# Gates packed for one transpose per pass, context matmuls in groups of four, and all engine orders remade

### What is the reference?

```python
x = x + 0.5 * ffn(layernorm(x))      # 1 shared + 8 routed experts, hidden 128
x = x + attn(layernorm(x))           # 16 heads of 16, causal window of 64 keys
x = x + 0.5 * ffn(layernorm(x))      # the same weights

# ffn
logits = einsum('btd,ed->bte', X, routing_W) + expert_bias
activation = sqrt(softplus(logits))
combine = the two largest of the 8 activations, zero elsewhere   # (tokens, 8)
hdn = silu(einsum('nd,edh->enh', Xf, rW1) + rb1)
y = einsum('enh,ehd->end', hdn, rW2) + rb2
routed = einsum('ne,end->nd', combine, y)
return silu(X @ sW1 + sb1) @ sW2 + sb2 + routed

# attn, for every head
scores = q . k over the last 64 positions * scale
ctx = softmax(scores) @ v
return ctx @ Wo
```

### What was edited?

- The gates and their copies (high part, low part, ones for the biases) fill 26 columns of 32 for each of the four token tiles instead of 58 of 128. The four tiles lie side by side, so one 128x128 transpose per pass takes the place of four, and the transposed tile `cft` is 128x128 instead of 128x512. The bias rows `b2s` and the selector `sel` get one version per token tile, zero outside its 32 rows.
- The store of the gates to DRAM is four DMAs of 8 rows of 128 instead of one of 8 rows of 512. Where TensorE spreads the gates itself (first and last pass), it takes four matmuls of 128 columns instead of one of 512.
- U takes four windows in one go, not two.
- One wait is added before aR. All lists of steps are new, and with them the idle matmuls: Z falls from 112 to 71 and Zg from 61 to 39.

```diff
-    CR = P
+    CR = 32
...
-        YB2, UG = 4, 2
+        YB2, UG = 4, 4
...
-        cft = sb("cft", [P, L], F32R)
+        cft = sb("cft", [P, P], F32R)
...
-                    sp.dma_start(gates[n % 2], cfrow).then_inc(f_g1, 16)
+                    for t in range(NT):
+                        sp.dma_start(gates[n % 2][:, t * P:(t + 1) * P], cfrow[CR * t:CR * t + E, :]).then_inc(f_g1, 16)
...
-                    nc.scalar.activation(cfrow, bank(s[0] + "C", b)[0:E, :], ACT.Copy).then_inc(f_cr, 1)
+                    nc.scalar.activation(cfrow, bank(s[0] + "C", b)[:, 0:P], ACT.Copy).then_inc(f_cr, 1)
...
-                    nc.scalar.activation(cft[:], bank(s[0] + "C", b), ACT.Copy).then_inc(f_cth, 1)
+                    nc.scalar.activation(cft[:], bank(s[0] + "C", b)[:, 0:P], ACT.Copy).then_inc(f_cth, 1)
...
+                    if 0 < b < B - 1:
+                        dve.wait_ge(f_res, 2 * nth("q", b - 1) + 2)
...
-                    for t in range(NT):
-                        mm = nc.tensor.transpose(tile[:, t * P:(t + 1) * P], cfs[:, t, :], ident[:])
-                    mm.then_inc(f_ct, 1)
+                    nc.tensor.transpose(tile[:, 0:P], cfs[:, :, :].rearrange("p t c -> p (t c)"), ident[:]).then_inc(f_ct, 1)
...
-                    nc.tensor.matmul(spread_to(m), sel[:, m:m + 1].to_broadcast([P, P]), cft[:], start=True, stop=True) \
-                        .then_inc(f_gpe, 1)
+                    for t in range(NT):
+                        mm = nc.tensor.matmul(spread_to(m)[:, t * P:(t + 1) * P], sel[:, t, m:m + 1].to_broadcast([P, P]), cft[:],
+                                              start=True, stop=True)
+                    mm.then_inc(f_gpe, 1)
...
-                            mm = nc.tensor.matmul(yb[:, t, :], cft[:, t * P:(t + 1) * P], b2s[:],
+                            mm = nc.tensor.matmul(yb[:, t, :], cft[:], b2s[:, t, :],
```

The steady round of TensorE, before and after:

```diff
-qY8-7 S1-5 U15-6 V1-5 pY0-4 S2-5 O0-6 P0-5 S3-5 pH1-4 P1-5 S4-5 pH2-4 O1-6 S5-5 pH3-4 U1-5 pH4-4 pY1-4 P2-5
-pH5-4 pH6-4 pY2-4 S6-5 P3-5 qX0-6 pY3-4 S7-5 qX1-6 pY4-4 U3-5 P4-5 qL-6 P5-5 pY5-4 S8-5 pH7-4 pY6-4 pH8-4
...
+qY8-7 U15-6 S2-5 V1-5 P0-5 O0-6 pY0-4 S3-5 P1-5 pH1-4 S4-5 pH2-4 O1-6 pH3-4 S5-5 P2-5 pH4-4 pY1-4 pH5-4 P3-5
+S6-5 pY2-4 pH6-4 U3-5 qX0-6 S7-5 qX1-6 P4-5 pY3-4 P5-5 qL-6 pH7-4 pY4-4 pH8-4 S8-5 P6-5 pY5-4 qH0-6 S9-5 pY6-4
...
```

More of the change, by code:

```diff
@@ L35 @@
+ph4-5 ex6-5 ex7-5 pgh5-4 ph5-5 qen-6 pt7-4 pgh6-4 pt8-4 ex8-5 ph6-5 pgh7-4 qt0-6 pgh8-4 qcr-6 ex9-5 ph7-5 qgh0-6
+qct-6 pN2-3 qt1-6 qt2-6 ex10-5 pxh0-3 pxh1-3 qgh1-6 qt3-6 aN2-4 qgh2-6 axh0-4 ph8-5 qt4-6 ex11-5 qgh3-6 ph9-5
+axh1-4 ph10-5 qgh4-6 pen-3 qt5-6 qh00-4 qh01-4 cth0-5 ex12-5 ph11-5 ex13-5 qt6-6 qh10-4 qgh5-6 ex14-5 ph12-5
+qgh6-6 qt7-6 qt8-6 ex15-5 qgh7-6 ph13-5 qgh8-6 pt0-3 ph14-5 qh11-4 ex0-4 ph15-5 pcr-3 pgh0-3 vh0-4 pct-3 cth1-5
+ex1-4 vh1-4 ph0-4 ex2-4 pt1-3 ex3-4
 """,
     "DVE": """
-qT-7 ri0-5 mx1-5 ctl1-6 ri1-5 vl1-5 mx2-5 aR0-6 mx3-5 ri2-5 mx4-5 ri3-5 pa1-4 pg1-4 aR1-6 pa2-4 qN1-6 pg2-4
@@ L43 @@
+vl1-5 mx4-5 pa1-4 pg1-4 ri3-5 pa2-4 aR1-6 pg2-4 qN1-6 mx5-5 pa3-4 pg3-4 pa4-4 pg4-4 ri4-5 pN1-3 mx6-5 pa5-4
+ri5-5 pg5-4 qxl0-6 pa6-4 qxl1-6 mx7-5 ri6-5 pg6-4 qLr-6 qLq-6 ri7-5 qR1-6 mx8-5 pa7-4 pg7-4 qR2-6 pa8-4 pg8-4
+mx9-5 qa0-6 ri8-5 qg0-6 ri9-5 mx10-5 pT-4 aN1-4 qa1-6 qa2-6 qg1-6 pxl0-3 qg2-6 pxl1-3 ri10-5 qa3-6 mx11-5 qg3-6
+pLr-3 qa4-6 qg4-6 axl0-4 mx12-5 ri11-5 axl1-4 pLq-3 pR1-3 qa5-6 ql00-4 ql01-4 ctl0-5 mx13-5 qg5-6 ri12-5 qa6-6
+mx14-5 ql10-4 ri13-5 qg6-6 ri14-5 qa7-6 mx15-5 pR2-3
 """,
@@ L48 @@
+pn9-5 qgl1-6 qgl2-6 pn10-5 pn11-5 qgl3-6
 """,
     "SP": """
[L50 to L51 removed]
+qsp1-7 qsp2-7 qsp3-7 qsp4-7 qsp5-7 qsp6-7 qsp7-7 QW0-5 ST00-5 ST01-5 LX-3 pG1-4 psp0-4 psp1-4 QW1-5 psp2-4 OUT-7
+psp3-4 VS-5 psp4-4 ST10-5 psp5-4 psp6-4 ST11-5 psp7-4 qG1-6 qsp0-6
 """,
@@ L61 @@
[L61 to L65, removed]
@@ new lines @@
+S0=0 pH6=1 S1=0 Z3=1 pH7=1 S2=0 pY3=1 pX0=2 S3=0 P0=0 pH8=1 P1=0 pY4=1 S4=0 pX1=2 pY5=1 P2=0 S5=0 pL=2 S6=0 P3=0
+pY6=1 P4=0 U3=0 pH0=2 S7=0 P5=0 pY7=1 S8=0 pY8=1 P6=0 Zg5=0 P7=0 S9=0 U7=0 S10=0 Zg9=1 aX0=1 aX1=1 P8=0 S11=0
+pC=2 P9=0 Q00=1 S12=0 Q01=1 pY0=2 pH1=2 S13=0 P10=0 Q10=1 S14=0 pH2=2 pH3=2 P11=0 Q11=1 P12=0 S15=0 U11=0 pY1=2
+P13=0 V0=1 S0=1 pH4=2 P14=0 pH5=2 S1=1 V1=1 S2=1 P15=0 pY2=2 U15=0 pY3=2 P0=1 S3=1 O0=0 O1=0 S4=1 pH6=2 P1=1
+pH7=2 pY4=2 P2=1 pH8=2 S5=1 qX0=0 qX1=0 P3=1 pY5=2 S6=1 qL=0 S7=1 qH0=0 P4=1 U3=1 P5=1 pY6=2 S8=1 qH1=0 P6=1
@@ new lines @@
+pt6=1 ex1=0 pt7=1 ex2=0 ph0=0 pgh5=1 pxh0=2 ex3=0 ph1=0 pgh6=1 pt8=1 pxh1=2 ex4=0 pgh7=1 ph2=0 ex5=0 ph3=0
+pgh8=1 ex6=0 ph4=0 pt0=2 ex7=0 ph5=0 ex8=0 ph6=0 ph7=0 pgh0=2 pen=2 ex9=0 aN2=1 cth0=0 axh0=1 axh1=1 ph8=0 pcr=2
+ph9=0 ex10=0 pct=2 qh00=1 qh01=1 ex11=0 ex12=0 pt1=2 ex13=0 ph10=0 qh10=1 pt2=2 ph11=0 pgh1=2 pt3=2 qh11=1
+ph12=0 pgh2=2 ex14=0 ex15=0 ph13=0 vh0=1 ex0=1 pt4=2 ph14=0 pgh3=2 ex1=1 ph15=0 pt5=2 cth1=0 ex2=1 pgh4=2 ph0=1
+vh1=1 pgh5=2 ex3=1 pt6=2 pt7=2 ph1=1 qN2=0 pgh6=2 ph2=1 qxh0=0 qxh1=0 pt8=2 ex4=1 ph3=1 ex5=1 qen=0 ex6=1 ph4=1
@@ new lines @@
+pa1=1 pg1=1 pa2=1 pg2=1 pa3=1 ql10=0 pg3=1 pa4=1 pg4=1 mx0=0 pa5=1 mx1=0 ri0=0 pg5=1 ql11=0 mx2=0 ri1=0 pa6=1
+mx3=0 pxl0=2 pa7=1 pg6=1 ri2=0 pg7=1 mx4=0 pxl1=2 ri3=0 mx5=0 pa8=1 ri4=0 pg8=1 pLr=2 ri5=0 mx6=0 pLq=2 mx7=0
+pa0=2 ri6=0 pg0=2 mx8=0 ri7=0 pT=1 ri8=0 aN1=1 mx9=0 pR1=2 mx10=0 ri9=0 pR2=2 axl0=1 axl1=1 mx11=0 mx12=0 ql00=1
+ri10=0 ql01=1 ri11=0 mx13=0 pa1=2 ql10=1 ri12=0 ri13=0 pg1=2 mx14=0 ctl0=0 pa2=2 pg2=2 mx15=0 ri14=0 pa3=2
+ql11=1 mx0=1 vl0=1 pg3=2 ri15=0 mx1=1 ri0=1 pa4=2 mx2=1 ri1=1 pa5=2 pg4=2 ctl1=0 pg5=2 ri2=1 mx3=1 vl1=1 aR0=0
@@ L100 @@
+aR1=0 qN1=0 pa6=2 pg6=2 mx4=1 ri3=1 pa7=2 pN1=3 mx5=1 qxl0=0 qxl1=0 pa8=2 mx6=1 pg7=2 ri4=1 qLr=0 ri5=1 qLq=0
+mx7=1 ri6=1 qR1=0 pg8=2 ri7=1 mx8=1 qR2=0 mx9=1 qa0=0 qg0=0 ri8=1 mx10=1 pT=2 ri9=1 aN1=2 ri10=1 qa1=0 qg1=0
+qa2=0 qg2=0 mx11=1 pxl0=3 pxl1=3 qa3=0 mx12=1 qg3=0 pLr=3 mx13=1 ctl0=1 ri11=1 axl0=2 qa4=0 axl1=2 ri12=1 pLq=3
+pR1=3 ql00=2 qa5=0 ql01=2 ri13=1 qg4=0 mx14=1 vl0=2 qa6=0 qg5=0 qg6=0 ri14=1 mx15=1 ri15=1 qa7=0 qg7=0 ql10=2
+pR2=3 qa8=0 pa0=3 qg8=0 mx0=2 pg0=3 ql11=2
 """,
     "POOL": """
-prs=0 Wz=0 pzz0=0 pgl0=0 pgl1=0 prs=1 pgl2=0 pgl3=0 pgl4=0 pgl5=0 pgl6=0 pgl7=0 pgl8=0 pgl0=1 rsa=0 pzz0=1
@@ L146 @@
-qY4=15 qH8=15 qY5=15 qY6=15 Z4=15 qY7=15 qY8=15
+S1=11 V1=11 pH1=12 S2=11 U15=10 qY8=9 S3=11 P0=11 O0=10 pH2=12 O1=10 S4=11 pY0=12 P1=11 pH3=12 P2=11 pH4=12
+pH5=12 P3=11 pY1=12 S5=11 qX0=10 pY2=12 S6=11 pH6=12 U3=11 qX1=10 P4=11 S7=11 pY3=12 S8=11 P5=11 qL=10 pY4=12
+pH7=12 S9=11 P6=11 pY5=12 pH8=12 qH0=10 qC=10 P7=11 pY6=12 qH1=10 S10=11 pY7=12 pY8=12 qH2=10 S11=11 P8=11
+pX0=13 U7=11 qH3=10 qY0=10 pX1=13 P9=11 qY1=10 S12=11 qH4=10 P10=11 S13=11 aX0=12 aX1=12 qY2=10 pL=13 Q00=12
+Q01=12 qH5=10 qY3=10 qH6=10 S14=11 Q10=12 qH7=10 P11=11 qY4=10 U11=11 P12=11 qH8=10 qY5=10 S15=11 P13=11 qY6=10
@@ new lines @@
+P14=11 pH0=13 pC=13 S0=12 P15=11 Q11=12 S1=12 U15=11 V0=12 qY7=10 S2=12 qY8=10 pH1=13 S3=12 P0=12 V1=12 pH2=13
+pY0=13 S4=12 pH3=13 P1=12 O0=11 O1=11 pY1=13 S5=12 P2=12 pH4=13 pH5=13 S6=12 pH6=13 pY2=13 P3=12 qX0=11 qX1=11
+pY3=13 S7=12 U3=12 P4=12 qL=11 pH7=13 pY4=13 pH8=13 S8=12 P5=12 qH0=11 pY5=13 S9=12 qC=11 pY6=13 P6=12 qH1=11
+P7=12 S10=12 pY7=13 pY8=13 P8=12 U7=12 qH2=11 S11=12 P9=12 qH3=11 pX0=14 qY0=11 S12=12 qH4=11 S13=12 qY1=11
+pX1=14 P10=12 aX0=13 qY2=11 aX1=13 P11=12 pL=14 S14=12 qH5=11 Q00=13 Q01=13 U11=12 qY3=11 S15=12 qH6=11 V0=13
@@ new lines @@
+P12=12 qH7=11 qY4=11 qH8=11 P13=12 qY5=11 Q10=13 qY6=11 P14=12 S0=13 pH0=14 S1=13 P15=12 qY7=11 U15=12 S2=13
+pC=14 V1=13 P0=13 S3=13 Q11=13 qY8=11 pH1=14 S4=13 O0=12 P1=13 O1=12 P2=13 pH2=14 pH3=14 pH4=14 pY0=14 S5=13
+pY1=14 pH5=14 P3=13 qX0=12 S6=13 pY2=14 pH6=14 U3=13 qX1=12 S7=13 P4=13 pY3=14 qL=12 pH7=14 pY4=14 P5=13 S8=13
+pY5=14 pH8=14 pY6=14 qH0=12 S9=13 P6=13 qC=12 qH1=12 P7=13 pY7=14 S10=13 pY8=14 P8=13 S11=13 U7=13 qH2=12 pX0=15
+P9=13 S12=13 qH3=12 qY0=12 S13=13 pX1=15 qY1=12 P10=13 qH4=12 S14=13 pL=15 aX0=14 qY2=12 aX1=14 P11=13 qH5=12
@@ new lines @@
+qY3=12 U11=13 Q00=14 S15=13 P12=13 Q01=14 qH6=12 qY4=12 P13=13 qH7=12 qH8=12 V0=14 P14=13 qY5=12 pH0=15 qY6=12
+Q10=14 qY7=12 P15=13 pC=15 S0=14 Q11=14 U15=13 S1=14 qY8=12 S2=14 V1=14 S3=14 P0=14 pH1=15 P1=14 S4=14 pH2=15
+O0=13 pY0=15 P2=14 O1=13 S5=14 pH3=15 pH4=15 pY1=15 pH5=15 P3=14 S6=14 pY2=15 U3=14 pY3=15 qX0=13 S7=14 P4=14
+qX1=13 pH6=15 P5=14 S8=14 qL=13 S9=14 pH7=15 pY4=15 pY5=15 pH8=15 P6=14 qH0=13 pY6=15 P7=14 S10=14 pY7=15 S11=14
+P8=14 qC=13 U7=14 pY8=15 S12=14 P9=14 qH1=13 qH2=13 qH3=13 P10=14 qY0=13 S13=14 qH4=13 qY1=13 aX0=15 qH5=13
@@ new lines @@
+S14=14 qY2=13 aX1=15 P11=14 qY3=13 Q00=15 Q01=15 Q10=15 P12=14 S15=14 qH6=13 qH7=13 U11=14 qY4=13 qY5=13 qH8=13
+V0=15 Q11=15 P13=14 qY6=13 P14=14 S0=15 V1=15 P15=14 S1=15 qY7=13 S2=15 U15=14 P0=15 S3=15 qY8=13 S4=15 P1=15
+O0=14 O1=14 P2=15 S5=15 Zg5=15 S6=15 P3=15 Zg7=15 S7=15 U3=15 P4=15 Zg4=14 qX0=14 Zg5=15 S8=15 P5=15 qX1=14
+P6=15 S9=15 qL=14 S10=15 qH0=14 P7=15 qH1=14 P8=15 S11=15 U7=15 qH2=14 P9=15 Zg4=14 qC=14 S12=15 P10=15 S13=15
```

(91 more changed lines are left out.)

282 lines of the change are left out of this document (77 added, 205 removed).

### Where does the old version spend its time?

One profiled execution on the slowest core, in us unless ns is written; L12 is line 12 of the kernel. 1 busy time (PEld: TensorE's weight loads), 2 busy tenths in 40 slices (PEclk: granted clock), 3 DMA queues, 4 the chain that ended last, 5 costly groups with the idle time before them and its releaser, 6 DMA issues.

```text
span 1534.7 us, 41465 instructions
## 1 busy us (share of the span) xinstructions
PE 1500.8 (98%) x13997; PEld 1355.1 (88%) x13997; DVE 1159.2 (76%) x4773; ACT 1132.0 (74%) x3416; POOL 802.3 (52%) x794
## 2 busy tenths in 40 slices
...
GB/s 120 32 190 148 151 112 192 84 180 132 98 173 106 193 98 149 144 105 185 92 182 117 131 133 122 188 84 180 130 98 174 109 187 82 141 120 129 128 57 28
DMA packets 264408, 199.66 MB, mean 130 GB/s; under 512 B 150875, under 2 KB 220934, under 8 KB 264198
## 3 DMA queue, kind: packets, MB, share of 16 engines
...
...
## 4 chain that ended last, share of the span: by engine, by line
PE 62%; DVE 14%; SPq 6%; issue 6%; DMA 4%; ACT 4%; POOL 4%; DVEq 0%; POOLq 0%; ACTq 0%
PE gb L1083 8%; PE gb L1085 8%; PE gb L1084 8%; PE yb L1083 6%; PE yb L1085 6%; PE yb L1084 6%; PE ptb L1161 5%; PE sb_ L1152 4%; SPq L594 3%; PE cxb L1180 3%; DMA gate<-gates_pair 2%; POOL gl L687 2%; DVE pr L949 2%; SPq L589 2%; PE gb L1202 2%
## 5 line engine op out<-in xcount | busy, mean ns | idle before, releaser
L687 POOL TENSOR_TENSOR gl<-ag,gh 128x512 fp32r<-128x512 f32 x288 | 387.4, 1350 | 309.8 <-ACT gh L790 305.9
L743 ACT ACTIVATE pr<-pr,mx 128x128 f32<-128x128 f32 x1024 | 397.2, 392 | 37.9 <-DVE mx L949 34.3
L670 POOL TENSOR_TENSOR pr<-pr,rinv 128x512 f32<-128x512 f32 x256 | 277.9, 1092 | 230.5 <-DVE rinv L957 229.1
L1083 PE MATMUL yb<-w2h,gh 128*128 128x256 f32 x1152 | 334.1, 290 | 3.3 <-POOL gl L687 2.8
L1084 PE MATMUL yb<-w2h,gl 128*128 128x256 f32 x1152 | 321.5, 279 | 0.0
L1085 PE MATMUL yb<-w2l,gh 128*128 128x256 f32 x1152 | 321.5, 279 | 0.0
L949 DVE CUSTOM_DVE_ANT_0 pr<-sb_,mask 128x128 f32<-128x128 f32 x1024 | 236.1, 286 | 71.8 <-PE ptb L1161 47.4
L805 ACT ACTIVATE tt<-gb,b1half 128x512 f32<-128x512 f32 x288 | 195.8, 681 | 117.3 <-PE gb L1085 101.2
L1083 PE MATMUL gb<-xh,w1h 128*128 128x512 f32 x576 | 241.4, 419 | 2.7 <-DVE ag L1021 2.5
L790 ACT ACTIVATE gh<-ag 128x512 fp32r<-128x512 f32 x288 | 178.8, 627 | 85.4 <-DVE ag L1027 51.7
L1021 DVE SCALAR_TENSOR_TENSOR ag<-gb,b,gate 128x512 f32<-128x512 f32 x256 | 188.7, 745 | 66.7 <-ACT tt L805 34.5
...
## 6 DMA issues: line engine op xcount, KB each, us to landing
...
ks<-qk_dram SPq DMA_DIRECT2D x256, 128.0 KB, 2.9
qs<-qk_dram SPq DMA_DIRECT2D x512, 64.0 KB, 2.5
...
```

The lines of the kernel that those rows point to most:

```text
L670: nc.gpsimd.tensor_tensor(pr[:, k], pr[:, k], rinv[:, k, :].unsqueeze(2).to_broadcast([P, NP, P]), ALU.mult).then_inc(a_pn, 1)
L687: nc.gpsimd.tensor_tensor(gl[:, k, :], ag[:, k, :], gh[:, k, :].bitcast(F32), ALU.subtract).then_inc(f_gl, 1)
L743: nc.scalar.activation(pr[:, k, r, :], pr[:, k, r, :], ACT.Exp, bias=mx[:, k, r:r + 1], scale=-1.0, accum_out=rsum[:, k, r:r + 1]).then_in ...
L1083: nc.tensor.matmul(dst, ah, bh, start=start, stop=False, **kw)
```

### How fast was the old version?

| what | value |
|---|---|
| median of 3 runs | 1532.63 us (1532.47 to 1535.62) |
| span of the profiled execution | 1534.7 us |
| TensorE matmul (PE) busy | 1500.8 us, 98%, 13997 instructions |
| TensorE weight load (PEld) busy | 1355.1 us, 88% |
| VectorE (DVE) busy | 1159.2 us, 76% |
| ScalarE (ACT) busy | 1132.0 us, 74% |
| GpSimd (POOL) busy | 802.3 us, 52% |
| granted TensorE clock | 9 (the top digit) in all 40 slices |

### What was predicted before the run?

TensorE, busy 1500.8 of 1534.7 us, was taken as the bound. Savings of 15 + 10.5 + 1, put at 26 us, less 2 us for new waits, took 1532.6 to about 1508 us, range 1492 to 1529 us.

### What happened to the run time?

Change in run time: +5.0%.

| | before | after |
|---|---|---|
| median, four runs each | 1534.12 us (1532.47 to 1536.27) | 1609.80 us (1607.31 to 1619.45) |
| ratio, 95% interval | | 1.0503 [1.0468, 1.0538] |
| span of the profiled execution | 1534.7 us | 1617.7 us |
| mean granted TensorE clock | 0.998 | 0.965 |

What follows compares the result with a forecast made beforehand.

Steps and rivals of the forecast that it cites:

- Merging two groups of context matmuls: Context matmuls on TensorE: groups of four leave 64 groups instead of 128, 0.23 us lost per group, about 15 us less.
- Three gate transposes fewer per pass: Gate transposes on TensorE: three fewer in each of 32 passes at 0.11 us each, 10.5 us saved.
- The idle matmuls: Filling matmuls in the gb banks, falling from 61 to 39: 5 us at most, counted as 1 us saved.
- the term of 2 us for all new waits: TensorE's new order must feed groups needing four probability tiles at once: 2 us of the saving given back.
- the gates' path: Gate store on its way to the broadcasts: four DMAs, a little later, but the broadcasts have slack; no time charged.
- The strongest way to slower: Four pt buffers held until a group has run: transposes wait about 0.6 us at 64 groups, 1545 us; slower 0.12.

### Why was the prediction wrong?

**The two main savings were sized well, and they did not decide.** Merging two groups of context matmuls was to save 0.23 us, 15 us in all; at the place read it saved 0.28 us, an estimated 18 us in all. Three gate transposes fewer per pass were to save 10.5 us; they saved 12. The idle matmuls were put at 1 us, from one of their two groups; the busy time of both fell by 17.5 us, all of it in the first and last elements, as the steady round has none. The larger groups brought no time: with groups of two put back and the rest as in the change, the kernel takes 1609.95 us against 1609.8.

**The step that failed** is the term of 2 us for all new waits. TensorE's idle time grew by 62 us, and its clock fell with it. What was argued for the term was one buffer; what was changed was the order of five engines. Within it, the gates' path was waved through: the store becomes four DMAs, a little later, ahead of broadcasts that have slack. They have none to spare. In the trace of the kernel before, VectorE already waits for the broadcast gates 11 times, 12.0 us together. The old kernel with nothing but its store split in four takes 1550.9 us instead of 1536.3. The prediction took TensorE's 98% for proof that only TensorE's work counts; but that share held only while the other engines' lists kept up with it, and 1 us more of issuing per pass was enough to lose 13 us.

**The main cause that the runs show** is that the gates, which go through DRAM, come back to VectorE too late, and that VectorE, which works through a fixed list, then delays the next pass's router, for which TensorE stops. VectorE's wait for gates grew from 12.0 to 48.1 us, and TensorE's for the router's input from 1.3 to 35.1 us, up to 6.2 us at a time. Edits that touch this path alone move the time: four stores issued from ScalarE's queue give back 18 us (1592.1), and the sixth broadcast issued ahead of the twelve key and query loads gives back 31 of the 75 (1579.1). SyncE's new order of broadcasts and loads costs nothing in the old kernel (1534.4 us), where the sixth broadcast goes out 41.1 us behind the first store of the queries, against 48.3 in the changed one. But this path is not the whole loss. With the stores on ScalarE's queue, VectorE's wait for gates is down to 9.5 us, less than in the kernel before, and the kernel is still 54 us slower.

**Each long wait cost more than its length.** After a wait of 6.18 us TensorE's 128x512 matmuls followed each other after 0.43 us, against 0.23 to 0.24 once the granted clock was back, and the mean clock fell from 0.998 to 0.965, an estimated 53 us. That is the larger part of why busy time rose by 20.7 us while an estimated 47.5 us of work were taken out; some 15 us of it stay open. The Trainium skill, "TensorE: Matmul & The Clock Gate", section "Part 1: The HAM clock gate (the "warmup" mystery)", says that the throttled state is the default and that activity releases it; the trace agrees, with a granted clock of 0.50 after the wait (the 1.2 GHz level) and 1.00 from 684 us on.

**The strongest way to slower was not the one that came, but it exists.** It held that four pt buffers kept until a group of four has run would make the transposes wait 0.6 us at each of 64 groups. In the changed kernel transposes wait for pt 1.1 us in all. With the same code under the old lists, though, groups of four took 15 us more than groups of two, and there ScalarE's copies into pt waited 13.6 us for context matmuls, up to 4.8 us at a time; that this wait makes the 15 us is not shown.

**How far the runs split the 75 us.** Packed gates under the old lists cost 33 us (1569.0). Of these the split store measures 13 in the old kernel, and the first store of the queries also comes 6 us later; the rest is open, and so is why TensorE's work itself grew there by some 14 us, with output-layer matmuls of 124 ns in place of 122. Groups of four under those lists cost 15 more (1584.0), and the new lists 26 more (1609.8). The shares hold for this sequence only, as under the new lists groups of four cost nothing. Within the new lists two moves, the sixth broadcast ahead of the loads and a gate product of GpSimd one step earlier, bring the kernel back to 1569.8 us. What costs the 33 us then left, no run shows. Waits of up to 3.9 us for the gates ahead of their transpose (28.7 us in all) are the largest part seen. Both moves were made in the steady round alone, and more than half of the loss lies outside it: going by the first scores of an element, the profiled run is 8 us behind the kernel before at the third element, where the steady round begins, 24 at the twelfth, where it ends, and 36 at the last instruction.
